# Joining the layer norm's half statistics on GpSimd instead of VectorE

## What was changed

For the first five groups GpSimd joins the halves of a whole group with six small instructions: the difference of the means and its square times 64, the sum of the squared deviations, the sum of the two, and the sum of the means times -0.5. ScalarE's square root takes that sum with a scale of 1/256. GpSimd makes the shift too, after VectorE's reciprocal. VectorE keeps the statistics and the reciprocal, which moves behind the statistics of the tile before; the last group stays as it was.

```diff
--- before.py
+++ after.py
@@ -65,6 +65,7 @@
 NODE_0 = PAD_TILES * P + SHIFT
 BN_STEPS = 4
 BN_PIECES = 2
+JOINS = 6
 GROUP = 5
 GROUPS = TILES // GROUP
 
@@ -132,6 +133,8 @@
         z = sb("z", [P, TILES, DIM])
         ln_stats = sb("ln_stats", [P, TILES, 6])
         ln = sb("ln", [P, TILES, 2])
+        ln_sum, ln_diff, ln_dev = sb("ln_sum", [P, TILES]), sb("ln_diff", [P, TILES]), sb("ln_dev", [P, TILES])
+        ln_square, ln_var = sb("ln_square", [P, TILES]), sb("ln_var", [P, TILES])
         ln_sd = sb("ln_sd", [P, TILES])
         ln_rs = sb("ln_rs", [P, TILES])
         ln_shift = sb("ln_shift", [P, TILES])
@@ -193,6 +196,7 @@
         z_ready, z_stats = sem("z_ready"), sem("z_stats")
         ln_ready, ln_sd_ready, ln_rs_ready = sem("ln_ready"), sem("ln_sd_ready"), sem("ln_rs_ready")
         ln_shift_ready = sem("ln_shift_ready")
+        halves_joined = sem("halves_joined")
         normed, pool_normed, dve_normed = sem("normed"), sem("pool_normed"), sem("dve_normed")
         stored = sem("stored")
 
@@ -384,10 +388,30 @@
                     pool.tensor_scalar(part, part, bn_scale[:, h:h + 1], bn_shift[:, h:h + 1],
                                        ALU.mult, ALU.add).then_inc(pool_affined[h], 1)
 
-            for t in POOL_NORMS:
-                pool.wait_ge(ln_shift_ready, 1 + set_of(t))
-                pool.tensor_scalar(z[:, t, :], z[:, t, :], ln_rs[:, t:t + 1], ln_shift[:, t:t + 1],
-                                   ALU.mult, ALU.add).then_inc(pool_normed, 1)
+            for g, (first, end) in enumerate(SETS):
+                part = slice(first, end)
+                if g < len(SETS) - 1:
+                    even, odd = ln_stats[:, part, 0:3], ln_stats[:, part, 3:6]
+                    pool.wait_ge(z_stats, end)
+                    pool.tensor_tensor(ln_diff[:, part], even[:, :, 1], odd[:, :, 1], ALU.subtract).then_inc(halves_joined, 1)
+                    pool.tensor_tensor(ln_dev[:, part], even[:, :, 2], odd[:, :, 2], ALU.add).then_inc(halves_joined, 1)
+                    pool.tensor_tensor(ln_sum[:, part], even[:, :, 1], odd[:, :, 1], ALU.add).then_inc(halves_joined, 1)
+                    pool.wait_ge(halves_joined, JOINS * g + 1)
+                    pool.tensor_tensor(ln_square[:, part], ln_diff[:, part], ln_diff[:, part], ALU.mult).then_inc(halves_joined, 1)
+                    pool.wait_ge(halves_joined, JOINS * g + 4)
+                    pool.tensor_scalar(ln_square[:, part], ln_square[:, part], float(DIM // 4), None,
+                                       ALU.mult).then_inc(halves_joined, 1)
+                    pool.wait_ge(halves_joined, JOINS * g + 5)
+                    pool.tensor_tensor(ln_var[:, part], ln_square[:, part], ln_dev[:, part], ALU.add).then_inc(ln_ready, end - first)
+                    pool.tensor_scalar(ln_sum[:, part], ln_sum[:, part], -0.5, None, ALU.mult).then_inc(halves_joined, 1)
+                    pool.wait_ge(halves_joined, JOINS * g + 6)
+                    pool.wait_ge(ln_rs_ready, g + 1)
+                    pool.tensor_tensor(ln_shift[:, part], ln_sum[:, part], ln_rs[:, part], ALU.mult).then_inc(ln_shift_ready, 1)
+                for t in POOL_NORMS:
+                    if first <= t < end:
+                        pool.wait_ge(ln_shift_ready, g + 1)
+                        pool.tensor_scalar(z[:, t, :], z[:, t, :], ln_rs[:, t:t + 1], ln_shift[:, t:t + 1],
+                                           ALU.mult, ALU.add).then_inc(pool_normed, 1)
 
 
         @block.scalar
@@ -501,8 +525,12 @@
             for g, (first, end) in enumerate(SETS):
 
                 act.wait_ge(ln_ready, end)
-                act.activation(ln_sd[:, first:end], ln[:, first:end, 1],
-                               ACT.Sqrt, bias=eps[:, 0:1]).then_inc(ln_sd_ready, 1)
+                if g < len(SETS) - 1:
+                    act.activation(ln_sd[:, first:end], ln_var[:, first:end],
+                                   ACT.Sqrt, bias=eps[:, 0:1], scale=1.0 / DIM).then_inc(ln_sd_ready, 1)
+                else:
+                    act.activation(ln_sd[:, first:end], ln[:, first:end, 1],
+                                   ACT.Sqrt, bias=eps[:, 0:1]).then_inc(ln_sd_ready, 1)
                 for piece in ACT_PIECES[1][ACT_EARLY + g:ACT_EARLY + g + 1]:
                     affine(1, *piece)
                 act.wait_ge(ln_shift_ready, g + 1)
@@ -755,14 +783,10 @@
             for g, (first, end) in enumerate(SETS):
                 for t in range(first, end):
                     add_row(t)
-                    if g and t == first + 1:
-                        aggregate(g - 1)
-                    if g and t == first + 2:
-                        invert(g - 1)
                     if t:
                         row_stats(t - 1)
                     if g and t == first + 2:
-                        shift(g - 1)
+                        invert(g - 1)
             row_stats(TILES - 1)
             last = len(SETS) - 1
             aggregate(last)
```

## The computation

```python
all_h = jnp.einsum('ni,rio->nro', h, weight)        # h = x [3125, 256], weight [8, 256, 256]
msg = all_h[src, rel]
agg = jax.ops.segment_sum(msg, dst, num_segments=h.shape[0])
mean = jnp.mean(agg, axis=0)
var = jnp.mean(jnp.square(agg - mean), axis=0)
out = (agg - mean) * jax.lax.rsqrt(var + BN_EPS) * gamma + beta
x = _layernorm(x + out, axis=-1)                     # (x - m) / sqrt(v + 1e-5)
```

## Where the time went without the edit

| what | value |
|---|---|
| median of three runs | 524.84 us (524.23 to 525.75) |
| profiled execution, its own time | 523.5 us |
| span of the profile | 521.0 us |
| VectorE busy | 314.8 us (60%) |
| GpSimd busy | 373.3 us (72%) |
| ScalarE busy | 100.2 us (19%) |

### Profiler output for the unedited kernel

The page is one execution under the profiler, slowest core; times in us unless marked ns, Lnnn a source line. Parts: engine busy times, 40 slices in busy tenths (PEclk is TensorE's granted clock), DMA queues, the critical chain, the costliest instruction groups (busy, mean ns, idle before and its releaser), DMA issues.

```text
span 521.0 us, 14852 instructions
## 1 busy us (share of the span) xinstructions
PE 433.6 (83%) x3338; PEld 404.6 (78%) x3338; DVE 314.8 (60%) x1015; ACT 100.2 (19%) x211; POOL 373.3 (72%) x403
## 2 busy tenths in 40 slices
PE   3789868987988988988988988987988988989963
PEld 1789868976887977887977887877887876879952
DVE  7566745765655665655665656665655665555486
ACT  6020210222022022022022022022021122010155
POOL 6777777777777777777777777777777777777222
PEclk9999979999989899989899989999989999999998
DMA  7433494333333343333333333333333333333106
GB/s 241 138 108 110 110 338 122 107 107 111 104 109 108 106 112 104 112 106 107 109 104 112 105 108 109 106 112 102 111 107 107 109 101 110 104 105 109 29 23 224
DMA packets 31065, 60.80 MB, mean 117 GB/s; under 512 B 8359, under 2 KB 18746, under 8 KB 31018
## 3 DMA queue, kind: packets, MB, share of 16 engines
q0 software_dynamic: 18432, 50.31, 33.5%
q1 hardware_dynamic: 11724, 9.60, 5.9%
q10 hardware_dynamic: 862, 0.43, 0.3%
HBM read 57.11 MB, written 3.20 MB: 116 GB/s over the span
## 4 chain that ended last, share of the span: by engine, by line
PE 56%; DVE 11%; issue 10%; POOL 9%; DVEq 7%; DMA 3%; ACT 1%; SPq 0%; POOLq 0%; ACTq 0%
PE sums L835 31%; PE proj L799 24%; POOL rows L330 9%; DVEq L632 4%; DVE ring L610 3%; DMA rows<-in_x,staged 3%; DVE select L604 2%; DVE ring L621 2%; DVE ring L623 1%; DVEq L621 1%; DVE ln_stats L733 1%; ACT z L510 1%; DVE z L728 1%; DMA dst_rows<-in_dst 1%; DVEq L610 0%
## 5 line engine op out<-in xcount | busy, mean ns | idle before, releaser
L330 POOL DMA_INDIRECT rows<-in_x,staged x384 | 364.3, 949 | 118.3 <-issue 110.6
L835 PE MATMUL sums<-select,rows 128*128 128x128 f32 x1536 | 257.5, 294 | 66.6 <-DVE select L604 34.8
L835 PEld LDWEIGHTS sums<-select,rows 128*128 128x128 f32 x1536 | 210.5, 200 | 92.3 <-DVE select L604 46.0
L799 PE MATMUL proj<-ring,w_sb 128*128 (+1 forms) x1664 | 250.3, 282 | 0.0
L610 DVE TENSOR_TENSOR ring<-ring,sums 128x256 f32 x391 | 164.9, 422 | 140.2 <-PE sums L835 137.2
L799 PEld LDWEIGHTS proj<-ring,w_sb 128*128 128x128 f32 x1664 | 221.6, 198 | 0.1
L604 DVE TENSOR_SCALAR select<-lattice,key 128x128 f32<-128x128 f32 x391 | 125.0, 320 | 12.2 <-DVE ring L623 8.0
L408 ACT ACTIVATE staged<-source 128x4 int32 (+1 forms) x97 | 19.7, 205 | 298.3 <-PE sums L835 298.1
L459 ACT ACTIVATE ring<-zeros 128x2048 f32 (+1 forms) x23 | 43.9, 1910 | 0.0
L411 ACT ACTIVATE agg_t<-proj 128x128 f32 (+1 forms) x52 | 14.4, 277 | 105.0 <-PE proj L799 54.1
L621 DVE TENSOR_TENSOR ring<-ring (+1 forms) x24 | 10.3, 428 | 39.4 <-issue 39.4
(11 more groups left out here) (86 smaller groups left out, 77.5 us busy)
## 6 DMA issues: line engine op xcount, KB each, us to landing
single_rows<-in_x SPq DMA_DIRECT2D x672, 1.0 KB
rows<-in_x,staged POOLq DMA_INDIRECT x384
single_rows<-in_x ACTq DMA_DIRECT2D x224, 1.0 KB
z<-in_x SPq DMA_DIRECT2D x1, 3072.0 KB
w_sb<-in_L_gnn_weight SPq DMA_DIRECT2D x1, 2048.0 KB, 10.0
out<-z SPq DMA_DIRECT2D x3, 640.0 KB
out<-z SPq DMA_DIRECT2D x1, 512.0 KB
out<-z SPq DMA_DIRECT2D x1, 384.0 KB
```

What stands on the lines that cost most here:

```text
L330: pool.indirect_dma_start(out=rows[0:edges, slot, :], out_offset=None, in_=x[:, :], in_offset=bass.IndirectOffsetOnAxis(ap=indices, axis=0 ...
L799: last = pe.matmul(proj[:, o, 0:P], w_sb[:, r, h, o * P:(o + 1) * P], ring[:, h, r, bass.ds(at, P)], start=(m == 0), stop=(m == STEPS // 2 ...
L835: last = pe.matmul(sums[:, k % SUM_SLOTS, half], rows[:, k, half] if period is None else single_rows[:, half], select[:, k % SEL_SLOTS, :, ...
```

## On the chip

The kernel needs nearly the same time, 0.47% more.

The median of ten executions is 527.24 us (526.3 to 527.96), against 524.72 us (524.0 to 525.83) in ten of the kernel before. The ratio is 1.0047, with a 95% interval of 1.0034 to 1.006: 2.5 us slower. The profiled execution took 527.13 us, its span is 524.4 us. The forecast was 525.1 us (523.9 to 526.3 us) and no difference; that failed. GpSimd's part is, counted in the diff, seven joining instructions a group and not six: six up to the release of the square root, then the multiple of the sum of the means; the shift is the eighth.

What follows compares the result with a forecast made beforehand. The tail was taken as held by VectorE at both ends and ScalarE between; -2.7 us of VectorE work and +2.5 to 3.5 us of waits gave about +0.3 us: 525.1 us, range 523.9 to 526.3 us.

Steps and rivals of the forecast that it cites:

- The step that failed: Tail behind the edge sums: -2.7 us of VectorE work plus 2.5 to 3.5 us of waits, about +0.3 us.
- new waits: VectorE's waits in the tail, for the slower join and in middle groups for ScalarE: 2.5 to 3.5 us.
- The credit: VectorE in the tail loses 22 of 25 aggregations, 2.0 us, and five shifts of about 0.15 us: 2.7 us together.
- this limit: In the last 20 us VectorE holds both ends, ScalarE the middle with five normalisations of 2.49 us in one piece.
- The waits per group: Between last statistics and inversion VectorE has 1.0 to 1.3 us of work, so waits 0.2 to 0.5 us in five groups.
- The join up to the release of the square root: GpSimd's three instructions in a row, then three dependent ones: 1.2 us (0.9 to 1.6), before a 0.3 us square root.
- The later first square root: In the middle groups it shifts ScalarE's whole queue of square roots and normalisations by some 0.6 us.
- The way to the other side: GpSimd's six instructions overlap, finishing within 0.7 us; VectorE stays the limit, about 522.5 us; faster by over 0.3%: chance 0.07.
- The hop for the shift: In the middle groups, GpSimd making the shift right after the reciprocal gives back about 0.2 us a group.

## Afterwards

### Why the prediction was wrong

**The main cause.** Each group's path from its last statistics to its shift became longer. With the join on GpSimd and the shift back on VectorE the kernel took 528.01 us; with the shift on GpSimd and the aggregation on VectorE it took 524.39 us, against 524.63 us for the unchanged kernel beside them. So the join alone makes the loss. With the join cut from seven GpSimd instructions to three, the first of which releases the square root, and the shift left on GpSimd, the kernel took 524.26 us, 3.0 us less than the 527.24 us of the change. So it is the length of GpSimd's chain. From the end of a group's last statistics to the end of its shift 1.5 to 2.0 us passed before; after the change it was 2.3 us in four groups and 3.1 us in the fifth. In that fifth group, the last one it joins, 2.26 us pass between the end of the last statistics and the square root, where 0.45 us passed before. Of the 2.26 us, 1.38 us are the joining instructions up to the release. The other 0.88 us are GpSimd's own normalisations of the group before, which stand ahead of them in its queue.

**How the 3.0 us divide.** With the square root released by GpSimd's first instruction, and all others still behind it, the kernel took 525.59 us: 1.65 us less than the change (527.24 - 525.59). Taking the superfluous instructions away as well gave another 1.33 us (525.59 - 524.26). In group five the shift then started 0.33 us behind the reciprocal (514.27 to 514.60 us), and not 1.18 us behind it, queued after the superfluous ones (517.35 to 518.53 us). The intervals of these runs are about 0.5 to 1 us wide each way, so the halves are rough and only their sum is firm. Against the unchanged kernel beside each, the three stand 2.5 us above, 1.0 us above and 0.3 us below it.

**The step that failed.** The prediction set 2.7 us of removed VectorE work against 2.5 to 3.5 us of new waits and got +0.3 us. Both terms missed, and both to the same side: the work was counted too high, the waits too low.

The credit was added up from the durations of the 22 aggregations and five shifts. But neighbouring instructions of VectorE overlap: before the change the shift of group three lasts 0.15 us, and the next statistics start 0.06 us behind its start (510.26 to 510.32 us). With the three-instruction join, which moves the same work away, the stretch from VectorE's first statistics in the tail to the end of its last normalisation took 17.94 us (498.95 to 516.89 us), against 18.55 us before (499.19 to 517.74 us). In front of its reciprocals VectorE stood idle for 2.07 us of it, against 0.61 us before. So its own work shrank by 2.1 us and not 2.7 us, 1.46 us of that went into longer waits, and 0.6 us were left in the trace. In the medians it is 0.3 us (524.26 against 524.53 us), and the interval of the ratio (0.9988 to 1.0008) doesn't tell it from zero. VectorE, nearly always busy in the tail before, came to the reciprocals sooner and found the square root still behind ScalarE's normalisations: in group two its input lay ready at 504.83 us, and ScalarE took it at 505.64 us. The prediction had named this limit ("the stage is held by VectorE at both ends and by ScalarE between") and then counted all of VectorE's saving in the sum nevertheless.

The waits were set at 2.5 to 3.5 us. In the trace after the change the same stretch took 21.74 us (499.07 to 520.81 us). VectorE stood idle for 4.6 us in front of its reciprocals, 4.0 us more than before, and for another 0.9 us in front of statistics that waited for TensorE.

**The waits per group.** VectorE was to stand still for 0.2 to 0.5 us in each of five groups; the trace has 0.82, 0.45, 0.44, 0.78 and 1.60 us, 4.1 us together. The join up to the release of the square root was estimated at 0.9 to 1.6 us and took 1.35 to 1.39 us, inside the range, but above the 1.2 us that the sum used. In group one the way from the end of the last statistics to the reciprocal took 1.82 us (501.91 to 503.73 us) where 1.5 us were forecast: 0.09 us until GpSimd starts, 1.39 us of join, 0.34 us for the square root. Group five waits longest, since its join starts 0.88 us behind the last statistics, after GpSimd's two normalisations of 0.55 us each; the prediction didn't follow GpSimd's own queue. The later first square root was to shift ScalarE's queue by 0.6 us. It came 6.4 us behind the start of the batch norm's shift instead of 5.5 us, 0.9 us later. VectorE's waits don't measure the loss by themselves: with the reciprocal placed a tile later, they fell to 2.3 us, and the kernel still took 526.73 us.

**The way to the other side** was given as a GpSimd chain of under 0.7 us that brings the time to 522.5 us. Three instructions that end within 0.69 us (501.94 to 502.63 us in group one), the release 0.20 us behind their start, brought 524.26 us. This condition leads to no change, not to a gain.

**The hop for the shift** was forecast as a gain of 0.2 us a group in the middle. With it alone the ratio was 0.9994 (0.9981 to 1.0007), so neither gain nor cost can be seen.

**TensorE** played no part in the forecast, and the trace after the change tempts to give it one: it waited 1.7 us for an affine piece that ScalarE does behind the delayed square root, and then ran at the lower of its two clocks while VectorE's statistics waited 0.93 us for it. With that piece moved ahead of the square root, the kernel took 527.0 us. And in two traces whose granted clock is 1.00 until 516 us, the tail up to VectorE's last normalisation took 23.60 us with the join on GpSimd and 20.66 us in the kernel before. So neither the pause nor the clock is the cause.

### What to carry to other kernels

When work leaves a busy engine for an idle one, follow one item through: from its last input to the first use of its result, with the new engine's queue in front. A chain of small dependent instructions is priced by the start-to-start distance of its links and by what the same engine has queued on either side, not by how idle that engine is on average. And before the relief is counted, take it from start to start as well, and look for the next engine that the relieved one waits for: its rows cap the credit.

### What the runs showed of the hardware

**Small GpSimd instructions.** On three to five elements per partition they last 0.19 to 0.25 us in the profile. Independent ones start 0.16 us apart (502.00, 502.16, 502.32 us); one that waits for the instruction just before it starts 0.28 us (502.48 to 502.76 us) or 0.41 us (502.76 to 503.17 us) behind its start, the longer one behind a `tensor_scalar`; in the other four groups it is 0.28 to 0.29 us and 0.37 to 0.39 us. The six instructions up to the release, 1.38 us, take longer than GpSimd's normalisation of two whole tiles, 1.09 us. The Trainium skill, Perfetto Trace Analysis, section GPSIMD Engine Instruction, advises to time GpSimd instructions by the start-to-start spacing and not by the reported duration; the rows here agree, as the 0.20 us of each overlaps its neighbour by 0.04 us. The GPSIMD Engine Reference of the Trainium skill, section 3.1 Elementwise — side-by-side cycle accounting, gives about 156 ns of dispatch for each VectorE instruction and says that GpSimd has two software hops in its dispatch where VectorE has one. No run here shows the dispatch by itself. The same shift as a `tensor_tensor` on 128x5 lasted 0.17 us on VectorE (504.42 us, in the trace of the join alone) and 0.20 us on GpSimd (504.06 us, after the change), no large difference for one. What differs is that six were needed up to the release, the last two each waiting for the one just before.

**The clock's low stretch moves.** In the changed kernel (us, busy time of the engines, granted clock, DMA share, GB/s), TensorE ran at the lower level, 1.2 GHz, for about 3.5 us of the first window, as the second one shows:

```profile
505.50:509.60 4.10, 4.10 (x18) 3.81 (x19) 2.72 (x9) 3.27 (x8) 1.47 (x8) 0.58 0.43 144
505.90:509.40 3.50, 3.50 (x16) 3.24 (x15) 2.12 (x8) 2.67 (x7) 1.33 (x8) 0.51 0.45 150
```

In the trace of the kernel with the early release the low stretch lies at the very start of the tail, where the kernels do not differ:

```profile
497.50:500.00 2.50, 1.63 (x6) 1.48 (x7) 0.82 (x4) 2.03 (x4) 1.79 (x3) 0.68 0.01 3
500.00:502.00 2.00, 2.00 (x10) 1.82 (x10) 1.19 (x3) 0.26 (x1) 0.00 (x0) 0.55 0.00 0
502.00:504.00 2.00, 2.00 (x17) 1.93 (x17) 1.54 (x5) 0.00 (x0) 0.00 (x0) 1.00 0.00 0
```

There the first group was ready for its join 6.7 us behind the start of the batch norm's shift instruction (497.66 to 504.36 us), and not 5.0 us as in the changed kernel's trace (496.97 to 502.00 us). In the profiled execution of the kernel before, and in that of the join alone, there was no such stretch before 516 us. A low stretch at the start thus made the first join of one trace 1.7 us later, not much less than the whole change; what the change costs is told by the medians and the intervals, and a pair of traces only shows where. The Trainium skill, TensorE: Matmul & The Clock Gate, section What's actually happening, says that the number of slow matmuls of one kernel varies from run to run; the traces here agree as far as different kernels with the same start of the tail can show it.
